# A graph attention layer and a graph convolution on one core: S pieces issued ahead of the power of the degrees, head 14 finished ahead of the shift of the codes

## The chip, the cores and the metric

The kernel runs on one core of a Trainium2 chip. A core has a matrix engine (TensorE, PE in the profile), a vector engine (VectorE, DVE), a scalar engine (ScalarE, ACT), a general engine (GpSimd, POOL) and a queue engine (SyncE, SP). Each has its own instruction stream; they meet through semaphores. Sixteen DMA engines move data; DMAs are issued from the SP, ACT and POOL streams. The metric is the device time of one execution in microseconds (us), lower is better.

## What is computed

The reference, cut to what matters. N is 2048 nodes, D is 512, H is 16 heads of DH = 32.

```python
def layer0(x, adj, W_seq, a1, a2, W_out, b_out):           # graph attention
    seq = (x @ W_seq).reshape(N, H, DH)
    score1 = einsum('nhd,d->hn', seq, a1)
    score2 = einsum('nhd,d->hn', seq, a2)
    scores = leaky_relu(score1[:, :, None] + score2[:, None, :], 0.2)
    attn = softmax(scores + (1.0 - adj)[None] * -65500.0, axis=-1)
    hidden = einsum('hij,jhd->ihd', attn, seq).reshape(N, D)
    return elu(hidden @ W_out + b_out)

def layer1(x, C, A):                                       # C = A = adj
    S = (A + A.T) * 0.5 + eye(N)
    dinv = S.sum(axis=1) ** -0.5
    return (C @ (dinv[:, None] * S * dinv[None, :])) @ x

x = layernorm(x + layer0(x, adj, ...))
out = layernorm(x + layer1(x, adj, adj))
```

## The kernel before, in words

All 2048 rows are 16 blocks of 128. The adjacency stays in SBUF as 8-bit codes: `adjT` is the transposed one, which ScalarE makes from float32 blocks that SP loads (`near`, L393). `S8` is to hold the sum of the matrix and its transpose, also as 8-bit codes.

The kernel has four stages.

1. **Start.** TensorE projects x by `W_seq`, ScalarE takes the results out and makes the codes, GpSimd clears `S8` (L329) and makes the values of head 0 for 12 of the 16 blocks (`first_values`, L331, ended by the steps at L345). VectorE builds head 0's masks and, at its end, the degrees `deg` (L659 to L664, semaphore `deg_r`).
2. **Heads.** For each of 16 heads TensorE multiplies values by the adjacency (L1030) and by the head's masks (L1046 to L1051), in four groups, one for each PSUM bank; each group counts `group_done` up. Meanwhile ScalarE and VectorE build the next head's masks (`compare`, L405; `own_compare` and `cut`, L598 and L603) from a row of scores that SP broadcasts over 128 partitions (L284 and L294). TensorE waits for all 16 masks before the masked part of a head (`masked`, L1034). Finishing a head is done by ScalarE (`late`, or `last_late` for head 15, group by group) and by six VectorE steps: `joined`, `scaled`, `lows`, `whole`, `inverse`, `divided` (L696 to L718). `lows` counts `low_read` up, for which ScalarE waits before it takes out the next head; `whole` counts `banks_read` up.
3. **Out projection.** TensorE turns the hidden rows (`turn_h`, L1060) and multiplies them by `W_out` (`project_out`, L1065); ScalarE moves the turned rows (L499); VectorE adds the bias (`lin`, L802) and makes elu and the norm, block by block. The first turns wait for `banks_read` of head 14 and for the first 12 heads (L1071, L1072); the last quarter of the columns waits for head 15 (L1079).
4. **Two products.** S times z, then the adjacency times that (L1095). They start when `s_ok` is there and the out projection is done.

`S8` is summed up by DMAs. GpSimd issues 64 pieces of half a block (128 x 1024 float32 values that are added into 8-bit cells), 32 from the transposed matrix (`near_v`) and then 32 from the matrix (`adj_v`). Each piece waits until the one before it has landed (`s_both`, L369), so they form one chain. After the 64th, VectorE shifts each code by three bits (L779, 16 instructions) and adds the identity (L782); this makes `s_ok`.

What sets the order around the change is the order of each engine's code, since an engine runs its instructions one after the other. On GpSimd, before: values of head 0, a wait for `deg_r`, the power of the degrees (L357) and its scaling (L359), a wait for `near_ok` and `s_zero`, then the 64 pieces. On VectorE, before: the masks of head 15, a wait for all 64 pieces (L776), the shift and the identity (L777 to L783), the six steps of head 14 (L784 to L789), and then head 15 group by group (`last_group`).

Of the kernel before, what the change touches and what calls it, by code (L numbers as in the profile page):

```python
# [4 lines left out]
N, D, H = 2048, 512, 16  # L5
P = 128
NB = N // P
# [29 lines left out]
ALU = mybir.AluOpType  # L37
# [5 lines left out]
S_SCALE = 2.0 ** -5  # L43
# [12 lines left out]
def build(nc, x, x_turned, adj, adj_turned, w_seq, a1, a2, w_out, b_out, out):  # L56
    ctx = ExitStack()
    with ctx:
        def sb(name, shape, dt):
            return ctx.enter_context(nc.sbuf_tensor(name, shape, dt))  # L60

        def sem(name):
            return ctx.enter_context(nc.semaphore(name))
# [20 lines left out]
        chalf = sb("chalf", [P, NB], fp32)  # L84
# [6 lines left out]
        deg = sb("deg", [P, NB], fp32)  # L91
        dinv = sb("dinv", [P, NB], fp32)
        dinvs = sb("dinvs", [P, NB], fp32)
# [46 lines left out]
        def sums(k, part):  # L140

            return bass.AP(psum, (NG * k) * CH + part * C, [[8 * CH, P], [CH, NG], [IW, IPB], [1, C]])
# [7 lines left out]
        def by_bank(t):  # L150
            return t.rearrange("p (g i) c -> p g i c", g=NG)
# [19 lines left out]
        near_ok = sem("near_ok")  # L171
# [5 lines left out]
        s_zero = sem("s_zero")  # L177
# [37 lines left out]
        deg_r = sem("deg_r")  # L215
        deg_ok = sem("deg_ok")
# [29 lines left out]
        adj_v = adj.rearrange("(b p) n -> b p n", p=P)  # L246
        near_v = adj_turned.rearrange("(b p) n -> b p n", p=P)
# [8 lines left out]
        def times_a(engine, s, done):  # L256

            engine.tensor_tensor(wtmp[:, s, :, :].rearrange("p k (h d) -> p (k h) d", d=DH),
                                 W.rearrange("p k (h d) -> p (k h) d", d=DH),
                                 a12[:, s, :].unsqueeze(1).broadcast_to((P, KB * H, DH)),  # L260
                                 ALU.mult).then_inc(done, 1)
# [53 lines left out]
        @block.gpsimd  # L315
        def _(pool):
            pool.memset(ident[:, :], 0.0).then_inc(consts, 1)
            pool.memset(chalf[:, :], -0.5).then_inc(consts, 1)
            pool.memset(ones16[:, :], 1.0).then_inc(consts, 1)
            pool.memset(ones8[:, :], 56.0).then_inc(consts, 1)  # L320
            pool.memset(adj8[:, :], ADJ8).then_inc(consts, 1)
            pool.wait_ge(consts, 5)
            pool.affine_select(out=ident[:, :], in_=ident[:, :], compare_op=ALU.not_equal, fill=1.0,
                               base=0, pattern=[[-1, P]], channel_multiplier=1).then_inc(consts, 1)
            for k in range(KB):
                pool.wait_ge(w_in[k], 16)
            pool.wait_ge(a12_in, 32)
            times_a(pool, 0, wmul1)
            pool.memset(S8[:, :, :].rearrange("p b n -> p (b n)").bitcast(fp32), 0.0).then_inc(s_zero, 1)  # L329

            def first_values(before, j0, j1):  # L331

                n, nb = before, j1 - j0
                w, t, dst = Wt[:, j0:j1, 0, :], Wt[:, j0:j1, 1, :], vals[:, 0, j0:j1, :]
                for kind in (0, 1):
                    c0 = kind * C
                    pool.wait_ge(built, n)
                    pool.tensor_tensor(w, seq[:, j0:j1, 0, :], vv[:, kind, j0:j1, 0:1].broadcast_to((P, nb, C)),
                                       ALU.mult).then_inc(built, 1)
                    pool.wait_ge(built, n + 1)  # L340
                    pool.tensor_scalar(dst[:, :, c0:c0 + C], w, 1.0 / VLOW, None, ALU.mult).then_inc(built, 1)
                    pool.wait_ge(built, n + 2)
                    pool.tensor_scalar(t, dst[:, :, c0:c0 + C], VLOW, None, ALU.mult).then_inc(built, 1)
                    pool.wait_ge(built, n + 3)
                    pool.tensor_tensor(dst[:, :, VC + c0:VC + c0 + C], w, t, ALU.subtract).then_inc(built, 1)  # L345
                    n += 4
            pool.wait_ge(scal_ok, 2)
            for q in range(Q):
                j0, j1 = QCUTS[q], QCUTS[q + 1]
                pool.wait_ge(seq_ok, j1)  # L350
                pool.memset(seq[:, j0:j1, :, DH:C], 1.0).then_inc(ones_in, 1)
                pool.wait_ge(ones_in, q + 1)
                first_values(8 * q, j0, j1)
            pool.wait_ge(built, 8 * Q)
            pool.sem_inc(vals_ok, 1)
            pool.wait_ge(deg_r, 1)
            pool.tensor_tensor(dinv[:, :], deg[:, :], chalf[:, :], ALU.pow).then_inc(deg_ok, 1)  # L357
            pool.wait_ge(deg_ok, 1)
            pool.tensor_scalar(dinvs[:, :], dinv[:, :], 1.0 / S_SCALE, None, ALU.mult).then_inc(deg_ok, 1)  # L359

            pool.wait_ge(near_ok, NB)
            pool.wait_ge(s_zero, 1)
            piece = 0
            for side in (near_v, adj_v):
                for b in range(NB):
                    for c in range(2):
                        at = slice(c * (N // 2), (c + 1) * (N // 2))
                        if piece:
                            pool.wait_ge(s_both, 16 * piece)  # L369
                        pool.dma_start(S8[:, b, at], side[b][:, at], accum_op=ALU.add).then_inc(s_both, 16)  # L370
                        piece += 1

            def less_one(b):
                pool.wait_ge(xres_in[b % 2], 16 * (b // 2 + 1))
                pool.tensor_scalar(xres[:, b % 2, :], xres[:, b % 2, :], -1.0, 1.0, ALU.add, ALU.mult)\
                    .then_inc(less1, 1)

            less_one(0)
            less_one(1)

            for n in range(2 * NB):
                s = n % 4
                if 2 <= n + 1 < NB:
                    less_one(n + 1)
                pool.wait_ge(mv_ok, n + 1)
                pool.tensor_scalar(rstd[:, s:s + 1], mv[:, s, 1:2], 1.0, EPS, ALU.mult, ALU.add).then_inc(var_ok, 1)  # L386
                pool.wait_ge(var_ok, n + 1)
                pool.tensor_tensor(rstd[:, s:s + 1], rstd[:, s:s + 1], chalf[:, 0:1], ALU.pow).then_inc(rstd_ok, 1)
# [158 lines left out]
        def _(dve):  # L547
# [144 lines left out]
            def joined(k, heads):  # L692
                dve.wait_ge(group_done, (heads + 1) * NG)
                dve.wait_ge(low_ok, 2 * heads)
                dve.wait_ge(hid_ok, heads)
                dve.tensor_tensor(by_bank(Nm[:, :, :]), sums(k, 1), by_bank(Rl[:, :, C:VC]), ALU.add).then_inc(joined_ok, 1)  # L696

            def scaled(h, heads):
                dve.wait_ge(joined_ok, heads)
                dve.tensor_tensor(Nm[:, :, :], Nm[:, :, :], up[:, :, bass.ds(h, 1)].broadcast_to((P, NB, C)),  # L700
                                  ALU.mult).then_inc(scaled_ok, 1)

            def lows(heads):
                dve.wait_ge(scaled_ok, heads)
                wide = by_bank(Nm[:, :, :])[:, :, 0:WIDE, :]
                dve.tensor_tensor(wide, wide, by_bank(Rl[:, :, 0:C])[:, :, 0:WIDE, :], ALU.add).then_inc(low_read, 1)

            def whole(k, heads):
                dve.wait_ge(low_read, heads + 1)
                dve.tensor_tensor(by_bank(Nm[:, :, :]), sums(k, 0), by_bank(Nm[:, :, :]), ALU.add).then_inc(banks_read, 1)  # L710

            def inverse(heads):
                dve.wait_ge(banks_read, heads + 2)
                dve.reciprocal(recip[:, :], Nm[:, :, DH]).then_inc(recip_ok, 1)

            def divided(h, heads):
                dve.wait_ge(recip_ok, heads)
                dve.tensor_tensor(hid[:, :, bass.ds(h * DH, DH)], Nm[:, :, 0:DH],  # L718
                                  recip[:, :].unsqueeze(2).broadcast_to((P, NB, DH)), ALU.mult).then_inc(hid_ok, 1)
# [38 lines left out]
            def last_group(g, h, k):  # L758
# [14 lines left out]
                dve.tensor_tensor(Nm[:, blocks, :], sums(k, 0)[:, g, :, :], Nm[:, blocks, :], ALU.add)\  # L773
                   .then_inc(last_ok, 1)

            dve.wait_ge(s_both, 16 * 4 * NB)  # L776
            for b in range(NB):  # L777
                s = S8[:, b, :].bitcast(u32)
# [2 lines left out]
            dve.wait_ge(s_code, NB)  # L781
            dve.tensor_tensor(diagonal, diagonal, ident_s[:, :].unsqueeze(1).broadcast_to((P, NB, P)), ALU.add,  # L782
                              saturate=False).then_inc(s_ok, 1)  # L783
            joined(0, H - 1)  # L784
            scaled(H - 2, H - 1)
            lows(H - 1)
            whole(0, H - 1)
            inverse(H - 1)
            divided(H - 2, H - 1)  # L789
            dve.wait_ge(hid_ok, H)  # L790
            for g in range(NG):
                last_group(g, H - 1, 1)
# [378 lines left out]
```

## Time and profile before

| | |
|---|---|
| median of three runs | 773.48 us (768.38, 773.48, 778.25) |
| the profiled execution | 770.81 us, of which the span from first to last instruction is 768.9 us |
| granted TensorE clock, mean | 0.985 of full speed |
| PE busy | 740.8 us (96%) |
| DVE busy | 535.1 us (70%) |
| ACT busy | 453.3 us (59%) |
| POOL busy | 149.8 us (19%) |

The stages stand in the trace at about 0 to 80 us (start), 80 to 463.7 us (heads), 474 to 542.6 us (out projection) and 542.6 to the end at 768.9 us (products). The profile's chain of work that ended last follows, from the last instruction backward, what each piece waited for; a long run of one thing in it is what the end hung on in that stretch. A timeline row gives the start, the time taken, the engine, the source line, the operation with its operands, and in brackets how long the engine had been idle and what ended that. A windows row gives, for a stretch, each engine's busy time, the granted TensorE clock (1.00 is 2.4 GHz, 0.50 is 1.2 GHz), the busy share of the DMA engines and GB/s.

### The profile page before, as it was taken

The numbers are of one execution on the slowest core, as the hardware profiler recorded it, in microseconds if no ns is written. First come the engines' busy times: TensorE is split into PE (matmuls) and PEld (weight loads), VectorE is DVE, ScalarE is ACT, GpSimd is POOL, SyncE is SP. The second block draws the span as 40 slices with busy tenths as digits, with TensorE's granted clock in tenths as the row PEclk, the third lists the DMA queues.
The fourth block names the chain that finished last, engine by engine and source line by source line (L and its number), as shares of the span: only waits on it lengthen the run. The fifth ranks groups of instructions, "written<-read, shape, count | busy, mean of one in ns | idle before, by whom it ended". The sixth has DMA issues, their size and how long they took to land.

```text
span 768.9 us, 23569 instructions
## 1 busy us (share of the span) xinstructions
PE 740.8 (96%) x10788; PEld 544.4 (71%) x10788; DVE 535.1 (70%) x771; ACT 453.3 (59%) x382; POOL 149.8 (19%) x185
## 2 busy tenths in 40 slices
PE   9998899999999999999999994999999999999997
PEld 5433899999999999999999992444444444444443
DVE  2563989999999988899999708699843322344434
ACT  0598899999999988899989701355421111100000
POOL 3365031111211111121212112233200000011011
PEclk9999999999999999999999996999999999999999
DMA  8894155655665566556654551112000000011111
GB/s 311 313 404 182 57 82 70 83 68 76 78 72 65 69 80 75 61 66 70 81 69 39 46 77 33 41 56 68 29 0 1 1 1 0 13 44 41 42 40 42
DMA packets 29393, 58.54 MB, mean 76 GB/s; under 512 B 3376, under 2 KB 11824, under 8 KB 27248
## 3 DMA queue, kind: packets, MB, share of 16 engines
q0 software_dynamic: 9216, 8.39, 20.2%
q1 hardware_dynamic: 18288, 45.39, 16.8%
q10 hardware_dynamic: 1792, 3.28, 1.3%
q8 instruction: 84, 1.38, 0.7%
q14 instruction: 13, 0.11, 0.0%
HBM read 77.89 MB, written 4.33 MB: 107 GB/s over the span
## 4 chain that ended last, share of the span: by engine, by line
DMA 47%; PE 36%; DVE 9%; issue 4%; ACT 3%; POOL 1%; ACTq 0%; POOLq 0%; DVEq 0%
PE pb L1095 28%; DMA S<-in_adj_turned 23%; DMA S<-in_adj 22%; PE pb L932 3%; PE pb L1065 3%; ACT adjT L395 2%; DMA big<-in_adj_turned 2%; DVE big L622 1%; DVE seq L831 1%; DVE rows L802 1%; DVE stats L806 1%; DVE rows L818 1%; DVE adjT L614 1%; DVE rows L816 1%; DVE S L779 1%
## 5 line engine op out<-in xcount | busy, mean ns | idle before, releaser
L405 ACT ACTIVATE big<-rows,room 128x2048 int8<-128x2048 f32 x172 | 327.4, 1996 | 1.3 <-DMA rows<-a_rows 1.3
L1046 PE MATMUL pb<-room,big 128*128 128x132 f16 x3072 | 190.5, 220 | 0.1
L1046 PEld LDWEIGHTS pb<-room,big 128*128 128x128 fp8e4 x3072 | 180.4, 97 | 0.5 <-issue 0.3
L603 DVE TENSOR_TENSOR big<-big,adjT 128x512 uint32<-128x512 uint32 x240 | 151.3, 684 | 6.1 <-ACT big L405 6.1
L1030 PE MATMUL pb<-room,adjT 128*128 128x66 f16 x4096 | 135.7, 196 | 3.9 <-issue 3.9
L1030 PEld LDWEIGHTS pb<-room,adjT 128*128 128x128 fp8e4 x4096 | 133.7, 98 | 4.3 <-issue 4.3
L1095 PE MATMUL pb<-big,S 128*128 128x512 f16 x512 | 110.7, 379 | 0.0
L598 DVE TENSOR_SCALAR big<-rows,negb 128x2048 uint8<-128x2048 f32 x84 | 107.6, 1292 | 1.0 <-DMA rows<-a_rows 1.0
L1095 PE MATMUL pb<-big,adjT 128*128 128x512 f16 x496 | 107.2, 379 | 0.0
L1095 PEld LDWEIGHTS pb<-big,S 128*128 128x128 fp8e4 x512 | 50.1, 98 | 60.7 <-issue 0.6
L1095 PEld LDWEIGHTS pb<-big,adjT 128*128 128x128 fp8e4 x496 | 48.5, 98 | 58.5
L536 ACT ACTIVATE rows<-pb 128x512 f32<-128x512 f32 x32 | 18.9, 594 | 107.4 <-PE pb L1095 107.4
L1051 PE MATMUL pb<-room,big 128*128 128x66 f16 x1024 | 73.6, 193 | 0.0
L1049 PE MATMUL pb<-room,big 128*128 128x66 f16 x1024 | 73.4, 192 | 0.0
L1049 PEld LDWEIGHTS pb<-room,big 128*128 128x128 fp8e4 x1024 | 69.0, 98 | 0.1
L1051 PEld LDWEIGHTS pb<-room,big 128*128 128x128 fp8e5 x1024 | 67.3, 97 | 0.0
L1065 PE MATMUL pb<-big,room 128*128 128x512 f32 x128 | 60.4, 615 | 1.6 <-ACT room L499 1.1
L370 POOL DMA_DIRECT2D S<-in_adj_turned x32 | 32.6, 1020 | 148.8 <-DMA S<-in_adj_turned 148.8
L370 POOL DMA_DIRECT2D S<-in_adj x32 | 33.1, 1033 | 144.3 <-DMA S<-in_adj 134.9
L932 PE MATMUL pb<-rows,seq 128*128 128x512 f32 x128 | 60.0, 621 | 0.5 <-ACT seq L400 0.5
L515 ACT ACTIVATE big<-rows 128x512 f16<-128x512 f32 x32 | 19.9, 622 | 66.8 <-DVE rows L826 66.8
L386 POOL TENSOR_SCALAR rstd<-mv 128x1 f32<-128x1 f32 x32 | 7.8, 243 | 253.8 <-DVE mv L810 248.3
(123 smaller groups left out, 599.9 us busy)
## 6 DMA issues: line engine op xcount, KB each, us to landing
big<-in_adj_turned SPq DMA_DIRECT2D x16, 1024.0 KB, 7.9
rows<-a_rows SPq DMA_DIRECT2D x60, 256.0 KB, 3.9
S<-in_adj_turned POOLq DMA_DIRECT2D x32, 128.0 KB, 5.5
S<-in_adj POOLq DMA_DIRECT2D x32, 128.0 KB, 4.9
room<-in_x SPq DMA_DIRECT2D x16, 256.0 KB, 2.6
out<-room SPq DMA_DIRECT2D x15, 256.0 KB, 2.0
seq<-in_x_turned SPq DMA_DIRECT2D x2, 1024.0 KB, 13.4
rows<-in_L_gnn_W_seq SPq DMA_DIRECT2D x4, 256.0 KB, 4.6
```

The source lines that it names most:

```text
L370: pool.dma_start(S8[:, b, at], side[b][:, at], accum_op=ALU.add).then_inc(s_both, 16)
L405: act.activation(masks[:, slot, t, :].bitcast(i8), rows[:, 1 - slot, :], ACT.Relu, bias=steepb[:, t, bass.ds(h, 1)], scale=STEEP).then_inc ...
L515: act.activation(dst, t3[:, n % 2, :], ACT.Copy, scale=LOW).then_inc(part_ok, 1)
L598: dve.tensor_scalar(masks[:, slot, t, :], rows[:, 1 - slot, :], negb[:, t, bass.ds(h, 1)], MASK8, ALU.is_gt, ALU.mult).then_inc(dve_cmp, 1)
L603: dve.tensor_tensor(m, m, adjT[:, t, :].bitcast(u32), ALU.bitwise_and).then_inc(masked, 1)
L932: last = pe.matmul(bank[:, :], xT[:, b, k, :], W[:, k, :], start=(k == 0), stop=(k == KB - 1))
L1030: pe.matmul(into, adjT[:, jb, ib * P:(ib + 1) * P].bitcast(fp8), vals[:, k, jb, 0:GC].rearrange("p (s c) -> p s c", s=2)[:, :, C:VC], star ...
L1046: last = pe.matmul(bank[:, i * IW:i * IW + GC], mask.bitcast(fp8), vals[:, k, jb, 0:GC], start=False, stop=(jb == NB - 1), skip_group_chec ...
L1049: pe.matmul(bank[:, i * IW:i * IW + VC], mask.bitcast(fp8), vals[:, k, jb, 0:VC], start=False, stop=False, skip_group_check=True)
L1051: last = pe.matmul(bank[:, i * IW:i * IW + VC], mask.bitcast(fp8w), vals[:, k, jb, VC:GC], start=False, stop=(jb == NB - 1), skip_group_ch ...
L1065: last = pe.matmul(pb[2 + b % 2][:, :], hT[:, b % 2, k, :], WO[:, k, :], start=(k == 0), stop=(k == KB - 1))
L1095: last = pe.matmul(pb[bank_of(n) + s][:, :], left[:, jb, b * P:(b + 1) * P].bitcast(fp8), right[:, jb, s, :], start=(jb == 0), stop=(jb == ...
```

## The change

On GpSimd the first 32 pieces of S (those from the transposed matrix) now stand ahead of the power of the degrees and its scaling; the other 32 stand behind them. The wait for `near_ok` ahead of the pieces is gone; the wait for `s_zero` stays. On VectorE the six steps of head 14 now stand ahead of the wait for the 64 pieces, the shift and the identity. No instruction is added or removed.

```diff
@@ GpSimd @@
             pool.wait_ge(built, 8 * Q)
             pool.sem_inc(vals_ok, 1)
-            pool.wait_ge(deg_r, 1)
-            pool.tensor_tensor(dinv[:, :], deg[:, :], chalf[:, :], ALU.pow).then_inc(deg_ok, 1)
-            pool.wait_ge(deg_ok, 1)
-            pool.tensor_scalar(dinvs[:, :], dinv[:, :], 1.0 / S_SCALE, None, ALU.mult).then_inc(deg_ok, 1)
-
-            pool.wait_ge(near_ok, NB)
             pool.wait_ge(s_zero, 1)
-            piece = 0
-            for side in (near_v, adj_v):
+
+            def add_side(side, piece):
+
                 for b in range(NB):
                     for c in range(2):
                         at = slice(c * (N // 2), (c + 1) * (N // 2))
@@
                             pool.wait_ge(s_both, 16 * piece)
                         pool.dma_start(S8[:, b, at], side[b][:, at], accum_op=ALU.add).then_inc(s_both, 16)
                         piece += 1
+
+            add_side(near_v, 0)
+            pool.wait_ge(deg_r, 1)
+            pool.tensor_tensor(dinv[:, :], deg[:, :], chalf[:, :], ALU.pow).then_inc(deg_ok, 1)
+            pool.wait_ge(deg_ok, 1)
+            pool.tensor_scalar(dinvs[:, :], dinv[:, :], 1.0 / S_SCALE, None, ALU.mult).then_inc(deg_ok, 1)
+            add_side(adj_v, 2 * NB)
@@ VectorE @@
+            joined(0, H - 1)
+            scaled(H - 2, H - 1)
+            lows(H - 1)
+            whole(0, H - 1)
+            inverse(H - 1)
+            divided(H - 2, H - 1)
             dve.wait_ge(s_both, 16 * 4 * NB)
             for b in range(NB):
                 s = S8[:, b, :].bitcast(u32)
@@
             dve.wait_ge(s_code, NB)
             dve.tensor_tensor(diagonal, diagonal, ident_s[:, :].unsqueeze(1).broadcast_to((P, NB, P)), ALU.add,
                               saturate=False).then_inc(s_ok, 1)
-            joined(0, H - 1)
-            scaled(H - 2, H - 1)
-            lows(H - 1)
-            whole(0, H - 1)
-            inverse(H - 1)
-            divided(H - 2, H - 1)
             dve.wait_ge(hid_ok, H)
```

On GpSimd, behind the values of head 0, the order with the semaphores that each row waits for was this before:

```order
L345 TENSOR_TENSOR room<-Wt 128x4x33 [waits built]
L357 TENSOR_TENSOR dinv<-deg,chalf 128x16 [waits built,deg_r]
L359 TENSOR_SCALAR dinvs<-dinv 128x16 [waits deg_ok]
L370 DMA S<-in_adj_turned 128x1024 [waits s_zero,near_ok]
L370 DMA S<-in_adj_turned 128x1024 [waits s_both] x31
```

and is this now (lines behind the change have moved by two, the DMA's by five):

```order
L345 TENSOR_TENSOR room<-Wt 128x4x33 [waits built]
L365 DMA S<-in_adj_turned 128x1024 [waits built,s_zero]
L365 DMA S<-in_adj_turned 128x1024 [waits s_both] x31
L370 TENSOR_TENSOR dinv<-deg,chalf 128x16 [waits deg_r]
L372 TENSOR_SCALAR dinvs<-dinv 128x16 [waits deg_ok]
L365 DMA S<-in_adj 128x1024 [waits s_both] x32
```

The first 32 pieces have moved ahead of the two small instructions and no longer stand behind `deg_r`.

On VectorE, behind the masks of head 15 (the last is the 128x512 step on `big`), the order is now the following; before, the two rows on S stood right behind the masks and the six rows from L698 to L720 behind them:

```order
L605 TENSOR_TENSOR big<-big,adjT 128x512 x8
L698 TENSOR_TENSOR Nm<-pb,Rl 128x528
L702 TENSOR_TENSOR Nm<-Nm,up 128x528
L708 TENSOR_TENSOR Nm<-Nm,Rl 128x4x99
L712 TENSOR_TENSOR Nm<-pb,Nm 128x528
L716 RECIPROCAL recip<-Nm 128x16
L720 TENSOR_TENSOR seq<-Nm,recip 128x16x32
L787 TENSOR_SCALAR S<-S 128x512 x16
L790 TENSOR_TENSOR S<-S,ident_s 128x16x128
L766 TENSOR_TENSOR Nm<-pb,Rl 128x132
```

The 17 instructions on S have moved behind the six of head 14 and still stand ahead of the first group of head 15.

## Rows read from the trace of the kernel before

**Rows 1.** The page's part 4: shares of the chain that ended last, by engine.

```profile
DMA 47%; PE 36%; DVE 9%; issue 4%; ACT 3%; POOL 1%; ACTq 0%; POOLq 0%; DVEq 0%
```

**Rows 2.** The chain in order of time: start, us, what.

```profile
471.33 0.71 DVE Nm L696
...
475.74 7.25 PE pb L1065 x12
...
484.73 0.70 DVE rows L802
```

**Rows 3.** The chain in order of time, its longest piece.

```profile
542.58 217.56 PE pb L1095 x1008
```

**Rows 4.** Timeline of POOL: values of head 0, the power, the first pieces.

```profile
69.78 0.42 POOL L345 TENSOR_TENSOR room<-Wt 128x132 f16<-128x132 f32 x1
95.72 4.37 POOL L357 TENSOR_TENSOR dinv<-deg,chalf 128x16 f32<-128x16 f32 x1 [25.53 <-DVE deg L664]
100.19 0.58 POOL L359 TENSOR_SCALAR dinvs<-dinv 128x16 f32<-128x16 f32 x1
100.74 1.07 POOL L370 DMA_DIRECT2D S<-in_adj_turned  x1
```

**Rows 5.** Instructions of tile S on POOL, issue durations in ns; landing times.

```profile
L370 POOL DMA_DIRECT2D S<-in_adj_turned x32: 862/862/1800, 100.7 to 281.3; - x32
...
DMA to landing us min/median/max: 4.6/5.1/7.3
```

**Rows 6.** Timelines of DVE and ACT around the end of the heads.

```profile
436.59 0.69 DVE L603 TENSOR_TENSOR big<-big,adjT 128x512 uint32<-128x512 uint32 x1 [0.34 <-ACT big L405]
463.34 5.46 DVE L779 TENSOR_SCALAR S<-S 128x512 uint32<-128x512 uint32 x16 [26.05 <-DMA S<-in_adj]
...
474.44 0.69 DVE L718 TENSOR_TENSOR seq<-Nm,recip 128x512 f32<-128x512 f32 x1
...
480.21 0.69 DVE L796 TENSOR_TENSOR seq<-Nm,recip 128x512 f32<-128x512 f32 x1
```

```profile
439.02 0.28 ACT L412 ACTIVATE Rl<-pb 128x132 f32<-128x132 f32 x1
473.41 0.34 ACT L416 ACTIVATE Rl<-pb 128x198 f32<-128x198 f32 x1 [34.11 <-DVE Nm L706]
```

**Rows 7.** Timeline of PE: the first turns after the heads, and a later projection.

```profile
474.17 1.54 PE L1060 MATMUL pb<-ident,seq 128*128 128x128 f32 x6 [10.51 <-DVE Nm L710]
...
494.47 3.60 PE L1065 MATMUL pb<-big,room 128*128 128x512 f32 x8
```

**Rows 8.** Windows: PE, PEld, DVE, ACT, POOL busy, PE clock, DMA share, GB/s.

```profile
444.40:446.10 1.70, 0.02 (x2) 0.00 (x0) 0.00 (x0) 0.00 (x0) 0.00 (x0) 1.00 0.99 131
```

```profile
463.66:474.17 10.51, 0.00 (x1) 0.00 (x0) 10.34 (x22) 0.76 (x5) 5.48 (x2) 0.60 0.16 50
474.17:479.50 5.33, 5.29 (x11) 2.86 (x12) 4.88 (x17) 1.60 (x6) 0.00 (x0) 0.50 0.01 3
```

```profile
448.53:453.50 4.97, 4.97 (x103) 4.97 (x101) 0.00 (x0) 0.00 (x0) 0.87 (x1) 1.00 0.50 30
```

```profile
100.70:281.30 180.60, 178.88 (x4451) 178.59 (x4448) 173.28 (x239) 173.67 (x104) 31.82 (x33) 1.00 0.58 74
```

**Rows 9.** Timelines: DVE's masks of head 0 and last mask of head 1, ACT, PE.

```profile
86.46 8.89 DVE L622 TENSOR_TENSOR big<-big,adjT 128x2048 uint32<-128x2048 uint32 x4
...
112.04 0.69 DVE L603 TENSOR_TENSOR big<-big,adjT 128x512 uint32<-128x512 uint32 x1 [1.20 <-ACT big L405]
```

```profile
83.50 28.51 ACT L405 ACTIVATE big<-rows,room 128x2048 int8<-128x2048 f32 x15 [1.29 <-DMA rows<-a_rows]
```

```profile
113.36 0.17 PE L1006 MATMUL pb<-adjT 128*128 128x1 f16 x1
```

**Rows 10.** Landing times of score rows, all, and the waits of PE.

```profile
DMA to landing us min/median/max: 3.0/4.0/6.3
```

```profile
PE pb L1030 <- issue: 3.9, 4, 1.7
```

## The prediction

> **What bounds the kernel now.** I read the chain that ended last first. DMAs hold 47% of it and TensorE 36% [rows 1]. That DMA share is odd for a kernel whose TensorE hardly rests, so the chain has to be read by place. Its last part is firm: the two products run without a gap from 542.58 us for 217.56 us [rows 3], so whatever makes them start earlier moves the end by as much. In front of them stands the out projection, and it hangs on this sequence: the 64th piece of S lands, VectorE shifts at 463.34, starts head 14's steps at 471.33, TensorE turns and projects from 475.74 and the first `lin` stands at 484.73 [rows 2]. The timelines show who was waiting. VectorE had finished the masks of head 15 at 436.59 + 0.69 = 437.3 and sat idle for 26.05 us for the pieces [rows 6]. ScalarE had head 14's sums out at 439.02 + 0.28 = 439.3, and then sat idle for 34.11 us for `lows` of head 14 [rows 6]. TensorE started again at 474.17 after 10.51 us of idling, so it had ended head 15 at 463.66 [rows 7]. That idle time is what can be won. Last, the granted clock: it was 0.60 on average over the idle stretch and 0.50 (1.2 GHz) from 474.17 to 479.50, when TensorE was working again [rows 8]. So the gap costs more than its own length.
>
> The earlier stage matters as little as the later one: through the heads TensorE has no gap that S causes, so the early start of the pieces gains nothing until the place above.
>
> **The change part by part.** *The first 32 pieces ahead of the power.* GpSimd is free at 69.78 + 0.42 = 70.2, but waits 25.53 us for the degrees, takes the power (4.37 us) and the scaling (0.58 us) and issues the first piece at 100.74 [rows 4]. Now it issues at 70.2. The chain of 64 pieces took 463.34 - 100.74 = 362.6 us [rows 4, 6], 5.7 us for one; moved whole it ends at 432.8. The wait for `near_ok` that is gone I cost at nothing: the pieces read the float32 matrix in memory and write `S8`, which was cleared long before, and neither uses the codes; what is left of the loads for the codes could at most meet the first piece, inside the slack found below.
>
> *The power between the halves.* It now runs while piece 32 is in flight. Issue, power and scaling take 0.86 + 4.37 + 0.58 = 5.8 us against a landing of 4.6 to 7.3, median 5.1 [rows 4, 5]: it adds 0 to 1.2 us to the chain, I take 0.8. Its readers are in the out projection, hundreds of us later. The pieces end at about **433.6**, ahead of the 437.3 at which VectorE is free.
>
> *Head 14 ahead of the shift.* VectorE now starts `joined` at 439.3, when ScalarE has the sums out. The six steps take 474.44 + 0.69 - 471.33 = 3.8 us [rows 2, 6] and end at 443.1. The shift and the identity take 471.33 - 463.34 = 8.0 us and end at 451.1, without a wait since the pieces are there. All this lies beside head 15 on TensorE. ScalarE then takes head 15's groups out as they end, and VectorE follows; all four groups and the last division took 480.90 - 475.13 = 5.8 us [rows 6], so even if none were done ahead, head 15 would be finished by about 463.7 + 0.2 + 5.8 = 469.7. Three of the four can be done before TensorE ends.
>
> Note that the reorder is worth nothing beside the early pieces. In the old order VectorE would shift from 437.3 to 445.3 and finish head 14 at 449.1, also long before 463.66. Alone, it would be worth something: pieces landed at 463.34, then 8.0 us on S and 5.8 us for head 15 give 477.1, and the last turn, projection and `lin` behind that (some 2 us; before, 484.73 - 482.99, where 482.99 is the end of the 7.25 us row [rows 2]) give about 479, **5.9 us** gained. The price of late pieces follows: head 15 must be there when the early projections end, near 470, so the pieces may land until about 456 at no cost. The slack is 22 us.
>
> *What TensorE does then.* At 463.66 everything that the first turns need is there. Before, turns, projections and first `lin` took 484.73 - 474.17 = 10.56 us at a clock of 0.50 in the first half. The clock fell in the gap; in the heads ahead of it, at work, it was 1.00 [rows 8], so without the gap I take 1.00. At full clock 8 projection instructions take 3.60 us, 0.45 each [rows 7], so the twelve take 5.4 in place of 7.25, 1.85 less. The six turns (1.54 us) may save 0 to 0.8, and ScalarE has the last group's sums to take out ahead of the turned rows; together I take 0.3. So `lin` of block 0 starts at 463.66 + 10.56 - 1.85 - 0.3 = 472.1, 12.6 us earlier. The 542.58 - 484.73 = 57.85 us from there to the products depend on TensorE, ScalarE and VectorE in turn and on nothing that was moved, so they stay.
>
> *Two side effects on DMAs.* In head 15 TensorE stood 1.7 us (444.40 to 446.10) with the DMA engines 0.99 busy [rows 8]; nothing that the profile shows held it. `W_out`, the bias and S were in flight. S no longer is: a gain of 0 to 1.7, I take 0.8. On the other side, the four loads of score rows for head 1, which land by 83.50 [rows 9], now meet a piece of S. A piece holds the DMA engines for 0.50 x 4.97 = 2.5 us [rows 8]. ScalarE waited 1.29 us for those rows, then worked 28.51 us without a pause, and its last mask was cut at 112.04 + 0.69 = 112.73, against 113.36 on TensorE [rows 9]. Only 0.6 us of slack, so the loss is 0 to 1.9; I take 0.6.
>
> The DMA page says the same in another way. The Trainium skill (DMA: Bandwidth & Descriptors, SWDGE vs HWDGE vs iDMA) has each DMA engine take turns between the queues that GpSimd's and the other engines' DMAs feed; by that, the rows would pay for about the piece's own traffic, the upper end. The trace has no pair of rows that isolates it.
>
> *A rule against the change.* Five pieces (70.2 to 100) are now issued while VectorE runs 128x2048 steps with two inputs, 2.2 us each [rows 9]. In the heads VectorE was busy 173.28 of 180.60 us [rows 8], and an issue still took 0.862 us in the median, 1.8 at most [rows 5]. So 5 x 0.9 = 5 us on the chain is the bound from rows. The Trainium skill (SBUF — State Buffer, SBUF: two separate sides) says that a DMA issued from GpSimd cannot have its descriptors written while VectorE holds the shared port; by that rule each piece would wait for a whole VectorE step, some 11 us in all. Both are inside the slack of 22 us.
>
> **The sum.** 12.6 + 0.8 - 0.6 = 12.8 us. The profiled execution took 770.81 us, span 768.9; it would take 758.0, span 756.1. It was 2.7 us under the median of 773.48, from which the same share gives 760.6. I forecast **760 us**, 1.7% less. Two per cent, about what a measurement of this kernel can tell from no change (the three runs spread over 9.9 us), would be 15.5 us.
>
> **The rivals.** *The forecast*: 0.65.
> *More than 2%*: all of the 1.7 us comes back, the turns gain their 0.8, the rows lose nothing: 12.6 + 1.7 + 0.5 = 14.8; the other gaps of this kind on TensorE (3.9 us in four [rows 10]) lie beside score rows or S and could shrink too. 755 to 758 us. For it speaks that each term has room; against it that 32 pieces stay where they were against the heads. With the scatter of medians, 0.17.
> *The pieces don't end earlier*: the early ones crawl, or the chain stretches by all that it starts earlier. Then only the reorder is left, 5.9 us: 767 us. It decides from 456 us on, 22 us of stretch; rows allow 5. 0.08.
> *Head 1 pays*: the score rows come the full 2.5 us late, and the gap in head 15 stays: 12.6 - 1.9 = 10.7, 762.7 us; 0.08.
> *Slower than before*: the same place, but the four loads go one behind the other. The slowest row landed after 6.3 us, the quickest after 3.0 [rows 10]; 4 x 6.3 - 3.0 = 22 us late, less 0.6 of slack, TensorE waits 21.6 at head 1: about 782 us. It decides at a delay of 13.4 us; against it, one piece at a time holds the engines for 2.5 us in 5.7. 0.02.
>
> **How the numbers follow.** The low end is 12.6 + 1.7 = 14.3 us off the lowest run, 754. The high end is the 767 of the second rival, which also takes in 10.7 off the highest run: 768. Faster by over 2% takes its 0.17 and a little of the forecast's scatter, 0.19; slower by over 2% (789) lies beyond what the rows allow, 0.02; within 2%, 0.79.
>
> **What would show it.** First piece issued near 70.2; 33rd piece near 257, with the power just ahead; last one landed near 434. VectorE waits for ScalarE at 437 to 439 and not for DMA, then head 14, then the shift, done near 451. TensorE without a wait of over 1.5 us near 463, clock 1.00 through 463 to 480, twelve projections in 5.4 us, first `lin` near 472, products from 530. Wrong would be: ScalarE idle well over 1.3 us for score rows near 82 and TensorE waiting for masks near 113; pieces landing after 456; a clock of 0.50 behind head 15; or a head 15 that ends elsewhere than at about 463.7.

## The result and the profile after

| | before | after |
|---|---|---|
| median, 19 runs each | 769.27 us (763.39 to 781.71) | 763.08 us (758.92 to 768.06) |
| ratio, with its 95% interval | | 0.9944 (0.9922 to 0.9966) |
| profiled execution | 770.81 us, span 768.9 | 765.5 us, span 763.4 |
| mean granted TensorE clock | 0.985 | 0.996 |

By the ratio, which leaves out executions over 1.5% above the fastest of their kernel, the change gains 0.6%, 2.6 to 6.0 us; the medians of all 19 differ by 6.2. The forecast was 760 us and 12.8 us gained. The median lies inside the range of 754 to 768, but less than half of the gain came.

What was to happen at the end of the heads did happen. The rows of after that answer to [rows 4] are GpSimd's timeline (start, us, engine, line, operation; in brackets the idle time ahead and what ended it):

```profile
71.22 1.04 POOL L365 DMA_DIRECT2D S<-in_adj_turned  x1 [0.67 <-POOL room L345]
76.48 0.88 POOL L365 DMA_DIRECT2D S<-in_adj_turned  x1 [4.22 <-DMA S<-in_adj_turned]
83.84 0.88 POOL L365 DMA_DIRECT2D S<-in_adj_turned  x1 [6.48 <-DMA S<-in_adj_turned]
...
248.39 0.87 POOL L365 DMA_DIRECT2D S<-in_adj_turned  x1 [4.10 <-DMA S<-in_adj_turned]
248.96 3.51 POOL L370 TENSOR_TENSOR dinv<-deg,chalf 128x16 f32<-128x16 f32 x1
252.56 0.26 POOL L372 TENSOR_SCALAR dinvs<-dinv 128x16 f32<-128x16 f32 x1
253.42 0.93 POOL L365 DMA_DIRECT2D S<-in_adj  x1 [0.60 <-DMA S<-in_adj_turned]
```

The first piece goes out at 71.22, the power lies behind piece 32 (issued at 248.39) and is hidden: piece 33 goes out 5.03 us behind piece 32, as any other. The rows that answer to [rows 6] are VectorE's and ScalarE's timelines, and the ones for [rows 7] come from the chain that ended last:

```profile
446.45 0.71 DVE L698 TENSOR_TENSOR Nm<-pb,Rl 128x528 f32<-128x528 f32 x1 [3.38 <-ACT Rl L414]
...
450.18 5.45 DVE L787 TENSOR_SCALAR S<-S 128x512 uint32<-128x512 uint32 x16
455.66 2.29 DVE L790 TENSOR_TENSOR S<-S,ident_s 128x2048 fp8e4<-128x2048 fp8e4 x1
...
471.03 0.34 ACT L418 ACTIVATE Rl<-pb 128x198 f32<-128x198 f32 x1 [3.40 <-PE pb L1053]
```

```profile
472.03 5.39 PE pb L1067 x12
...
479.15 0.70 DVE rows L804
```

VectorE no longer waits for DMAs, TensorE no longer waits ahead of the first turns, the twelve projections take 5.39 us at full clock, and the first `lin` stands 8.2 us behind the end of head 15, not 21.1. But head 15 ends at 471.0 and not at 463.7, 7.3 us later. Where, three rows show: ScalarE (answers to [rows 9]) and TensorE at head 1, and TensorE in head 15.

```profile
85.40 7.68 ACT L407 ACTIVATE big<-rows,room 128x2048 int8<-128x2048 f32 x4 [4.17 <-DMA rows<-a_rows]
```

```profile
114.69 0.18 PE L1008 MATMUL pb<-adjT 128*128 128x1 f16 x1 [2.37 <-DVE big L605]
114.73 4.57 PE L1048 MATMUL pb<-room,big 128*128 128x132 f16 x48
```

```profile
453.48 2.19 PE L1032 MATMUL pb<-room,adjT 128*128 128x66 f16 x64 [1.99 <-issue]
```

ScalarE now waits 4.17 us for the score rows. TensorE waits 2.37 us for head 1's masks, and then 48 instructions take 4.57 us that take 2.97 elsewhere. The gap of [rows 8] in head 15 is still there, 1.99 us in place of 1.73. And the waits of TensorE have grown outside of these places too; of after, the rows that answer to [rows 10]:

```profile
PE pb L1032 <- issue: 5.3, 8, 2.0
PE pb L1008 <- DVE big L605: 2.4, 1, 2.4
PE pb L1048 <- issue: 2.2, 2, 1.1
```

These rows give the idle time in us, the number of gaps and the longest. Eight gaps of 5.3 us and two of 2.2 us in place of four of 3.9 us, none of them with a releaser in the profile ("issue").

### The profile page after: what moved, and what is told of

The parts are those of the page before. It is cut to its first block, busy times and chain, and to the rows that moved or that the text cites. A ratio compares the mean times of both kernels' runs of the same rounds, so it can differ in the third digit from the quotient of the medians.

```text
span 763.4 us, 23568 instructions
## 1 busy us (share of the span) xinstructions
PE 739.2 (97%) x10788; PEld 543.2 (71%) x10788; DVE 535.9 (70%) x771; ACT 453.4 (59%) x382; POOL 142.4 (19%) x185
## 3 DMA queue, kind: packets, MB, share of 16 engines
q8 instruction: 84, 1.38, 0.7%
## 4 chain that ended last, share of the span: by engine, by line
PE 81%; ACT 7%; DVE 6%; DMA 3%; issue 2%; ACTq 0%; SPq 0%; POOL 0%; POOLq 0%; DVEq 0%
PE pb L1097 28%; PE pb L1048 22%; PE pb L1032 15%; PE pb L1053 4%; PE pb L1051 4%; ACT big L407 4%; PE pb L934 3%; PE pb L1067 2%; DMA big<-in_adj_turned 2%; ACT adjT L397 2%; DVE seq L833 1%; DVE rows L804 1%; DMA rows<-a_rows 1%; DVE stats L808 1%; DVE rows L820 1%
## 5 line engine op out<-in xcount | busy, mean ns | idle before, releaser
L1067 PE MATMUL pb<-big,room 128*128 128x512 f32 x128 | 58.5, 599 | 2.0 <-ACT room L501 1.9
L857 DVE TENSOR_TENSOR rows<-pb,rows 128x512 f32<-128x512 f32 x16 | 11.1, 692 | 65.7 <-PE pb L1097 62.1
```

The costliest lines, as they stand in the source:

```text
L1067: last = pe.matmul(pb[2 + b % 2][:, :], hT[:, b % 2, k, :], WO[:, k, :], start=(k == 0), stop=(k == KB - 1))
```

## How the heads are measured below

TensorE starts each group of a head with one small instruction (`gate`, L1008 of after), and its start times cut the heads into steps that are the same in every kernel here. The table is worked out from these starts in each timeline: *head 1* is from its first unmasked group to its masked part being over, *heads 2 to 14* from there to the start of head 15, *head 15* to its masked part. *End* is the start of that part plus 15.5 us. Without any gap the first takes 23.5, the second 306.1 (measured without the pieces; 13 x 23.54 gives 306.0) and the third 8.2 us. All in us, one profiled execution each.

```
kernel (profiled execution)        head 1  heads 2-14  head 15   end    first lin   behind end
before                              23.5      309.4      10.1   463.7    484.7        21.1
before, second trace                23.5      306.2       9.8   460.4    481.6        21.2
before, third trace                 24.7      306.4      10.5   460.3    470.2         9.9
after                               28.3      313.5      10.3   471.0    479.2         8.2
after, second trace                 25.6      312.5      11.3   468.5    477.2         8.7
after, third trace                  28.8      314.2      10.4   471.5    479.6         8.2
reorder on VectorE alone            23.5      312.5      10.9   465.8    481.2        15.4
early pieces alone                  26.5      309.5      10.4   463.9    472.1         8.2
pieces behind head 1's score rows   23.5      310.0      10.0   462.6    470.8         8.2
 the same, W_out in four loads      24.1      313.3       8.2   462.3    470.4         8.2
 the same, again                    24.1      311.0       8.2   461.0    469.1         8.2
after, without the pieces of S      23.6      306.1      10.3   458.7    466.9         8.2
pieces of a whole block             29.1      331.2      10.4   489.3    497.5         8.2
pieces of a quarter block           23.5      307.6      12.1   462.3
```

## The experiments

The theories. **A**: the loss is at head 1, by a collision of one piece with the score rows, and in gaps of TensorE that come from where DMA bursts fall. **B**: the profiled execution was an unlucky one. **C** (formed behind the first four kernels): the idle time of 10.5 us in the trace of before was that execution's.

### The changed kernel again

No edit.

> The changed kernel again, for a second trace. Of the 7.3 us by which its heads end later than before, the trace shows about 3 at head 1 (score rows land at 85.4 behind a piece of S, ScalarE starts 1.9 us later, TensorE waits 2.4 us and then works at 1.2 GHz for 4 us) and 4.4 in gaps of TensorE that nothing in the profile explains (issue). Theory A (collision at head 1, and gaps that follow from where DMA bursts fall against TensorE's instruction loads): the wait at head 1 is there again within 1 us, the gaps sum to 5 to 10 us again. Rival B (the profiled run was an unlucky one): wait at head 1 under 1 us, gaps under 5 us. Ratio to before 0.990 to 0.997 by both.

> The changed kernel on the same chip as the next one, for a comparison of the two and a third trace: median near 763, wait of TensorE at head 1 of 2 to 3 us as in the other two traces, first lin 8.2 to 8.7 us behind head 15's end.

Measured: median 762.9 us against 767.37 us of before (ratio 0.9946, 0.9912 to 0.9981), and in the other comparison 761.89 against 764.98 (0.9969, 0.9935 to 1.0002). TensorE's wait at head 1 was 1.9 us in the second trace and 3.0 in the third, after 2.4 in the first. In the third, TensorE again went on slowly behind it:

```profile
114.43 0.18 PE L1008 MATMUL pb<-adjT 128*128 128x1 f16 x1 [3.00 <-DVE big L605]
114.47 4.57 PE L1048 MATMUL pb<-room,big 128*128 128x132 f16 x48
```

In the second trace, with the shortest wait, there was no slow stretch. Head 1 cost 4.7, 2.1 and 5.2 us over its 23.5. B falls. On the second chip the interval of the ratio reaches 1, so the gain alone is not clear of the noise there.

### One part alone

The reorder on VectorE without the early pieces:

```diff
+            joined(0, H - 1)
+            scaled(H - 2, H - 1)
+            lows(H - 1)
+            whole(0, H - 1)
+            inverse(H - 1)
+            divided(H - 2, H - 1)
             dve.wait_ge(s_both, 16 * 4 * NB)
...
-            joined(0, H - 1)
-            scaled(H - 2, H - 1)
-            lows(H - 1)
-            whole(0, H - 1)
-            inverse(H - 1)
-            divided(H - 2, H - 1)
             dve.wait_ge(hid_ok, H)
```

> Only the VectorE part: head 14 ahead of the shift, the pieces of S start at about 100 us as before. The prediction put it at 5.9 us gained, since pieces land at about 463.3, the 17 steps on S take 8.0 and head 15's last groups 5.8 us behind them. Theory A: heads as before (TensorE ends head 15 near 463.7), first lin near 479, ratio 0.992 to 0.994. Rival B, by which the heads' end wanders by several us from run to run whatever is changed: head 15 ends 3 us or more away from 463.7.

Measured: 764.89 against 767.37 us, ratio 0.9956 (0.9921 to 0.9991). That is 2.5 us between the medians where the prediction had 5.9; the interval, 0.7 to 6.1 us, takes in both. The last piece landed at 464.3 and the first `lin` came 16.9 us behind it, against 21.4 before and 15.5 by the prediction (8.0 + 5.8 + 1.7). Its chain shows most of the missing 1.4 us: the last two projections ran slowly, behind a wait of 5.9 us and with a granted clock of 0.50.

```profile
464.29 5.46 DVE S L785 x16
...
477.40 0.70 DVE seq L796
...
478.99 2.07 PE pb L1065 x2
```

In the chain of before the same two took 1.14 us. Head 15 ended at 465.8, 2.1 us off the 463.7, short of the 3 us that I had set for the rival; but heads 2 to 14 took 3.1 us more, with the pieces of S issued as before. So gaps vary without early pieces, too.

The early pieces alone are the GpSimd part of the change; VectorE is left as before.

> Only the GpSimd part: 32 pieces ahead of the power, head 14's steps on VectorE behind the 17 steps on S as before. Theory A and the prediction: the order on VectorE gives nothing once the pieces are early, so the time is that of the whole change within 1 us, ratio 0.992 to 0.997, first lin 8.2 us behind the end of head 15, head 14 finished about 8 us later than in the changed kernel. Rival: the order matters by itself (lows late, ScalarE late with the last groups): 2 us or more above the whole change.

Measured: 761.05 us on the chip where the whole change took 762.9; ratio 0.9925 (0.9895 to 0.9954). VectorE shifted at 437.0 and had head 14 done at 448.5, 15 us ahead of the end of head 15. The reorder gives nothing measurable beside the early pieces, as predicted; whether it even costs the 1.9 us between the medians, the intervals leave open.

### The first piece behind head 1's score rows

```diff
+            pool.wait_ge(rows_in[1], 16 * RQ)
             add_side(near_v, 0)
```

> The changed kernel, but GpSimd issues the first piece only once the four loads of score rows for head 1 have landed (one more wait). First piece near 83, last landed near 446 of the 456 that are free. Theory A: rows land at 82 to 83, no wait of over 0.5 us on TensorE at head 1 and no half clock behind it; heads 3 to 4 us shorter than in the changed kernel, ratio 0.986 to 0.991. Rival (the head 1 loss is made up elsewhere, or moves to another gap): the same time as the changed kernel within 1 us.

Measured: 759.44 us, against 762.9 us of the changed kernel on the same chip; ratio 0.991 (0.9875 to 0.9945) against 0.9946. ScalarE started at 82.1 after a wait of 1.4 us, TensorE did not wait at head 1 (its masked part followed 2.05 us behind the group before, as without any gap), head 1 took 23.5 us, and S was there in time: VectorE went from head 14 straight to the shift at 442.15. GpSimd's timeline:

```profile
82.59 1.05 POOL L365 DMA_DIRECT2D S<-in_adj_turned  x1 [11.55 <-DMA rows<-a_rows]
```

The 11.4 us that the pieces start later cost nothing, and 3.5 us come back between the medians. ScalarE waits 3.9 to 4.9 us for the score rows in all four traces in which pieces start at 71, and 1.1 to 2.1 us in all others. The collision is shown.

### Two more traces of before

> The kernel before again, for a second trace. In six traces so far the heads from the first masked part of head 1 to the last masked part of head 15 took 319.5 to 323.9 us, with gaps of TensorE of 4 to 9 us in them; the trace that the prediction used was the shortest. Theory C (the idle time of 10.5 us ahead of the first turns was that run's: S's chain sets when the turns start, and a longer row of gaps in the heads is hidden in the wait): heads end 2 to 5 us later, TensorE's idle time ahead of the turns is 5 to 9 us, first lin still about 21.4 us behind the last piece. Rival (the heads of the kernel before are always short, 319 to 320 us, and the change makes them longer): idle time 10 to 11 us again.

> The kernel before, a third trace, same expectations: by theory C the idle time of TensorE ahead of the turns differs from the other traces by some us and the sum of gaps plus idle time stays nearly the same; by the rival 10 to 11 us of idle time each time.

Both traces went against C, and for another reason than the rival's. The heads took 306.2 and 306.4 us, shorter than in the first trace, not longer. But the two executions took 767.91 and 756.36 us, and what differed was S:

```profile
460.39 5.46 DVE L779 TENSOR_SCALAR S<-S 128x512 uint32<-128x512 uint32 x16 [26.06 <-DMA S<-in_adj]
```

```profile
450.30 5.46 DVE L779 TENSOR_SCALAR S<-S 128x512 uint32<-128x512 uint32 x16 [16.82 <-DMA S<-in_adj]
```

```profile
460.85 0.88 PE L1060 MATMUL pb<-ident,seq 128*128 128x128 f32 x6 [0.51 <-DVE Nm L710]
```

From the first issue (100.74, 101.05 and 99.77) to the last landing the 64 pieces took 362.6, 359.3 and 350.5 us. In the third trace they were done 10 us before head 15, so TensorE waited 0.51 us and the time was already below the median of after. The time of before hung on a chain of DMAs that differed by 12 us between three executions. That its spread of 18 us comes from there mainly is likely and rests on these three and on the spread of after, 9 us, where the chain is off the path.

### Without the pieces

All 64 pieces and the wait for them are left out; S is only the identity, so the second product is another one.

```diff
-            add_side(near_v, 0)
...
-            add_side(adj_v, 2 * NB)
...
-            dve.wait_ge(s_both, 16 * 4 * NB)
```

> The changed kernel without the 64 pieces of S (S8 stays zero but for the identity, so the second half of the result is another one); waits for them are left out. Theory A (TensorE's unexplained gaps are instruction loads that stand behind DMA bursts): the gaps in heads 1 to 14 fall from 4 to 7 us to under 1.5 us, while the one in head 15 behind the loads of W_out and the bias (1.7 to 3.1 us) stays; no wait at head 1; first masked part of head 1 to last of head 15 316 to 317 us; total about 5 to 8 us less than the changed kernel. Rival (the gaps belong to the program, at places where its code is loaded, whatever the DMAs do): gaps as before, 319 us or more.

Measured: 752.73 us (752.23 to 753.45), ratio 0.9806 (0.9755 to 0.9857). No gap in heads 2 to 14, 306.1 us, and no wait at head 1. Of TensorE's unexplained gaps one stays, that in head 15. Waits of TensorE from 127 us to the end of the heads:

```profile
PE pb L1029 <- issue: 2.0, 1, 2.0
```

So the gaps in heads 2 to 14 go with the pieces, and the one in head 15 stays. By itself one trace without gaps would not show the first, since the second and third trace of before have none there either, with the pieces; the whole blocks and the instruction loads below bear it out. The forecast had given half of the gap in head 15 to S. The spread of the four executions is 1.2 us.

### W_out in four loads

On top of the wait for head 1's score rows:

```diff
-            sp.dma_start(WO, w_out.rearrange("(k p) n -> p k n", p=P)).then_inc(wo_in, 16)
+            for k in range(KB):
+                if k:
+                    sp.wait_ge(wo_in, 16 * k)
+                sp.dma_start(WO[:, k, :], w_out[k * P:(k + 1) * P, :]).then_inc(wo_in, 16)
+            sp.wait_ge(wo_in, 16 * KB)
...
-            pe.wait_ge(wo_in, 16)
+            pe.wait_ge(wo_in, 16 * KB)
```

> As e4_rows (pieces wait for head 1's score rows), and W_out comes as four loads of 256 KB, each issued when the one before has landed, then the bias. Theory A: no burst of over 1 us ahead of head 15's last unmasked group, so the gap there falls from 1.8 to 3.1 us to under 1 us, W_out is still there before head 15 ends; 1 to 3 us less than e4_rows, ratio to before 0.985 to 0.991. Rival (the gap is at that place of the code whatever is loaded): gap of 1.8 to 3.1 us, time as e4_rows.

> The version with the wait for head 1's score rows and W_out in four loads again: 4 to 7 us below the changed kernel on the same chip, of which 3 to 4 from head 1 and about 2 from the gap in head 15; ratio to before 0.982 to 0.990. If its earlier ratio of 0.985 was luck, it lands within 2 us of the changed kernel.

Measured: 757.18 us, ratio 0.9851 (0.9803 to 0.9899; the version without this edit had 759.44 and 0.991 in another comparison), and then 756.38 us against 761.89 of the changed kernel on the same chip, ratio 0.991 (0.9876 to 0.9943). In both traces head 15 has no gap, 8.2 us to its masked part. TensorE's timeline of the second, where the gap had been:

```profile
443.46 2.19 PE L1037 MATMUL pb<-room,adjT 128*128 128x66 f16 x64
445.48 0.17 PE L1013 MATMUL pb<-adjT 128*128 128x1 f16 x1
```

The loads went out from 437.5 on and were done by 451.5, ten us before they were needed. This version is 5.5 us under the changed kernel; it is the fastest complete kernel here. Head 1 is 3.5 and head 15 2.5 us shorter than in the changed kernel, as means over the traces, which covers the 5.5. The edit parts the load and sends the bias behind it; which of the two ends the gap was not tested apart.

### The size of a piece

Whole blocks (256 KB written, 32 pieces) and quarters (64 KB, 128 pieces) in place of halves (128 KB), both on top of the wait for head 1's score rows. The edit for whole blocks; that for quarters is its mirror:

```diff
-                    for c in range(2):
-                        at = slice(c * (N // 2), (c + 1) * (N // 2))
+                    for c in range(1):
+                        at = slice(0, N)
...
-            add_side(adj_v, 2 * NB)
+            add_side(adj_v, NB)
...
-            dve.wait_ge(s_both, 16 * 4 * NB)
+            dve.wait_ge(s_both, 16 * 2 * NB)
```

> As e4_rows, but S is summed in 32 pieces of a whole block (256 KB) in place of 64 of half a block: the same bytes, each burst about twice as long. Theory A, in this form: TensorE's next instructions are loaded some us ahead, and a gap appears only where a burst delays the load beyond that lead; so longer bursts give longer gaps. Gaps in heads 1 to 14 sum to over 8 us, against 2 to 8 with half blocks and 0 without S, and the time is 2 to 8 us above e4_rows, though the chain ends early (near 83 + 32 x 8.5 = 355 us). Rival D (what costs is the engine time of DMAs, about 160 us in both): gaps of 2 to 8 us, time as e4_rows within 2 us. Rival E (each issue or landing costs, and half as many cost half): gaps under 3 us, 2 us or more below e4_rows.

> As e4_rows with 128 pieces of a quarter block (64 KB). With some 3.5 to 4.5 us each the chain takes about 500 us and ends near 580, past the heads, so the total gets 80 us or more longer; the heads are what is read. Theory A (a gap appears where a burst delays an instruction load beyond its lead): gaps in heads 1 to 14 under 1 us, first to last masked part 316 to 317 us as without S, against 320 with half blocks and 342 with whole ones. Rival (each landing disturbs TensorE by itself): as many gaps as with half blocks or more, 320 us or more.

Measured: whole blocks 787.65 us, ratio 1.0313 (1.0252 to 1.0374), slower than before by 23 us, although S was complete near 350 us, long ahead of its use. Waits of TensorE from 127 us to 463 us:

```profile
PE pb L1033 <- issue: 14.1, 9, 3.1
PE pb L1054 <- issue: 3.4, 2, 2.3
PE pb L1049 <- issue: 0.6, 1, 0.6
```

and of the kernel with quarters, from 127 to 437 us:

```profile
PE pb L1033 <- issue: 1.2, 2, 0.8
```

The same bytes add to heads 2 to 14, over the gap-free 306.1 us, 25 us with whole blocks (median landing 8.3 us), 0.1 to 8.1 in the eleven traces with halves (about 5; 3.9 to 7.2 in the three of them with this wait) and 1.5 in the one with quarters (3.7). Of the 25 us, 18 are gaps; most of the rest is slow work behind three of them, at a granted clock of 0.50. Rivals D and E fall by the whole blocks: neither the bytes nor the number of pieces sets the gaps, the size of one piece does. That quarters are better than halves is not shown, since 1.5 lies inside the spread of the halves. With the piece its single packets grow too (512, 1024 and 2048 bytes in the traces), and for the pieces of S nothing tells the two apart. I had set under 1 us for the quarters; and they did not spare head 15 (12.1 us: a gap of 2.4 us, and a granted clock of 0.50 behind it), so that from the first masked part to the last it was 319.7 us and not the 316 to 317 expected. Their chain ended near 635 us, far behind the heads, and the one execution took 939.71 us, so they are no way out.

## Why the prediction was wrong, point by point

- **When the pieces start and end: right.** First at 71.2 (70.2 forecast), last issue at 428.6 and landed near 433.3 (433.6). The power added nothing.
- **VectorE's order, and the slack of 22 us: right as far as tested.** The six steps took 3.8 us, S 7.8 us. The reorder alone gained 2.5 us between the medians (forecast 5.9), beside the early pieces nothing. The first piece could start 11 us later for free; the other half of the slack was not tested.
- **TensorE behind head 15: right.** 8.2 us to the first `lin` (8.4 forecast), twelve projections in 5.39 us (5.4), granted clock 1.00, and from the first `lin` to the end 284.2 us as before.
- **"The four loads of score rows ... now meet a piece of S", 0 to 1.9 us, 0.6 taken: this term failed on its size.** The meeting was read right and so was its kind. Before, the rows kept ScalarE waiting 1.29, 1.46 and 2.06 us; now it waited 4.17, 3.90 and 4.91 us. What I left out is what TensorE does behind a wait. The slack of 0.6 us was counted from a trace in which TensorE reached head 1 about 1.8 us later than it now did, and after the waits of 2.4 and 3.0 us its granted clock fell: 0.60 on average over 114.7 to 119.0 in the window of after below. Not every such wait does that: with the early pieces alone TensorE waited 2.8 us and went on at 1.00, in the second window. Head 1 cost 4.0 us as a mean of the three traces of after, and 0.0 to 1.2 us in the eight traces with pieces of half a block, or none, that had no meeting; the 1.2 is in the third trace of before, where TensorE waited 1.0 us for masks.

```profile
114.70:119.00 4.30, 4.30 (x47) 4.30 (x48) 4.30 (x6) 4.30 (x4) 0.36 (x1) 0.60 0.82 95
```

```profile
113.20:117.50 4.30, 4.26 (x88) 4.27 (x89) 4.30 (x6) 4.30 (x4) 0.88 (x1) 1.00 0.60 90
```

The rule of the Trainium skill that was cited there (DMA: Bandwidth & Descriptors, on queues taking turns) agrees with the direction. The other one was applied to the wrong steps. The Trainium skill (SBUF — State Buffer, SBUF: two separate sides) says that GpSimd is kept from writing descriptors while VectorE runs one of its two-port performance modes; the prediction took it to hold for any two-input step and made 11 us of it. The trace shows no such delay: in the trace of after the six pieces issued from 71.2 to 100.8 followed each other after 5.3, 7.4, 5.0, 5.1 and 6.9 us, 1.2 us above five times the mean spacing of 5.67.

- **"S no longer is: a gain of 0 to 1.7, I take 0.8": wrong.** The gap in head 15 is W_out's and the bias's own. It was 2.0 us without any piece and went away when W_out came in four loads.
- **"Through the heads TensorE has no gap that S causes": wrong, and this is the step that failed most.** The trace had four gaps with no releaser, 3.9 us in all, and I named them only in a rival. Those in heads 2 to 14 are S's, and they end when TensorE's next instructions have been loaded (last section). With the pieces started at 71 us these heads took 7.4, 6.3, 8.1 and 3.4 us over 306.1, with the pieces started at 82 us 3.9, 7.2 and 4.9, at 100 us 3.3, 0.1, 0.3 and 6.3. That an early start makes this more is suggested by the means (6.3, 5.3 and 2.5) and not shown, since each row spreads about as widely as they differ. Before, they were free as long as the heads ended ahead of S; now each delays the end.
- **The base was an execution on the slow side.** Its chain of pieces took 362.6 us, those of two others 359.3 and 350.5, and its 770.81 us lie 3.4 over the median of 767.4 that the larger set of runs gives. The gain was worked out against the idle time of one execution, 10.5 us, where another one had 0.5.

The account closes on the second trace of before, 767.91 us, which is at the median. Its first `lin` stands at 481.6; those of after at 479.2, 477.2 and 479.6, mean 478.7, a gain of 3 us. It is made of 12.8 us behind head 15 (21.2 to a mean of 8.4), less 9.9 us by which head 15 ends later (460.4 to a mean of 470.3). Of the 9.9, head 1 takes 4.0, heads 2 to 14 take 7.2 and head 15 takes 0.9, while head 1 starts about 2 us earlier, which no run ties to the change. With the measured gain of 2.6 to 6.0 us this agrees. But the 7.2 is taken against a trace that had next to no gaps: against the first trace of before, the prediction's own, it is 4.0 (and the gain is 12.7 us behind head 15, less 6.6 by which head 15 ends later). How much the change itself adds in heads 2 to 14 stays open.

## What to carry to other kernels

Moving a long chain of transfers off the path is not free for the engine that it used to wait for: what had been hidden in the wait, small stalls of that engine included, becomes path, so price it before counting the whole idle time as gain. Gaps of TensorE with no releaser are worth an experiment that leaves the transfers out; here that showed about 10 us, head 1's loss included. Here, splitting one load of 1 MB and starting another chain 11 us later gave back half of it. And where a time hangs on 64 transfers in a row, take several traces of before: one execution's wait was 10.5 us, another's 0.5.

## What was unexpected about the hardware

TensorE's gaps with no releaser end with the load of its own instructions. The profile counts 84 packets of 1.38 MB in all on an instruction queue (q8), 16 KB each, the same in every kernel. They are TensorE's: its 10788 matmuls and as many weight loads make 128 of each for one packet, and in the products, where 128 matmuls take 27.6 us, a packet starts about every 27.6 us; in the heads it is about every 5.3. By the times of the packets in the 14 traces, all 76 such gaps of over 0.3 us inside the heads end 1.2 to 1.6 us after one of these packets has ended. The gap in head 15 shows it best, since the DMA engines moved next to nothing in it:

```profile
452.00:453.00 1.00, 0.00 (x0) 0.00 (x0) 1.00 (x4) 0.00 (x0) 0.00 (x0) 1.00 0.03 4
```

It lies from 451.5 to 453.5. In the trace of after one instruction packet starts at 442.2 and the next only at 451.0, right behind W_out's load, which landed at 450.9. The packets by queue in the window 451.0:451.1 (packets, MB, share) show it; it ends at 452.0:

```profile
q8 instruction: 1, 0.02, 62.8%
```

With W_out in four loads the instruction packets around this place came at most 5.8 us apart, and there was no gap. That bursts of other DMAs are what holds such a load up is inferred from what each edit did: with the same 8 MB of accumulating pieces written beside the heads, heads 2 to 14 took 1.5, 0.1 to 8.1 and 25 us over 306.1 for pieces of 64, 128 and 256 KB, and 0.0 without pieces; one load of W_out of 1 MB, with the bias behind it, gave a gap of 1.5 to 2.6 us in each of the 12 traces that have it, and four loads of 256 KB gave none in two.

What makes the chain of 64 pieces 12 us longer in one execution than in another stays open, and so does whether an early start makes the gaps more.
